# Order of the work within one edge lot of a graph-attention layer: products, one-hots, transposes, register loads and the block copy

### What is the reference?

```python
N, C, HEADS, E = 6250, 256, 4, 206250            # edges with both directions and self loops
xn = _layernorm(x)
Wh = (xn @ W.T + b).reshape(N, HEADS, HEAD_DIM)
alpha_src = einsum('nhd,hd->nh', Wh, a_src); alpha_dst = einsum('nhd,hd->nh', Wh, a_dst)
e = leaky_relu(alpha_src[idx_i] + alpha_dst[idx_j], 0.2)
ex = exp(e - segment_max(e, idx_i)[idx_i])
out = segment_sum((ex / denom[idx_i]) * Wh[idx_j], idx_i)      # per node i over its edges
x = x + out + _L0_mix_ref(xn[None], ...)[0]      # linear attention + MLP, dense
x = x + _L0_ffn_ref(_layernorm(x)[None], ...)[0] # shared MLP + 2 of 4 experts, dense
return x
```

### Which lines change?

TensorE loads the block numbers and the PSUM bank numbers of a lot into registers at the start of the lot, ahead of its semaphore waits. Its transposes for the lot two ahead move from before the sums to inside them, before the last of the four groups. VectorE's one-hots for the lot two ahead move from between the weights and the products to behind the products. ScalarE takes the weights first, then the copy of the transposed one-hots, now of the lot one ahead instead of two ahead, then the copy of the finished block. No instruction is added or removed in a steady lot.

```diff
-            def by_node(it, l):
+            def blocks_of(n):
+                return words_of(mybir.EngineType.PE, blk[0:1, ds(n * GROUPS, GROUPS)], NB - 1)
+
+            def by_node(it, l, blocks):
                 n = number(it, l)
                 pe.wait_ge(s_ot, n + 1)
                 wait_freed(pe, s_scored, n)
-                blocks = words_of(mybir.EngineType.PE, blk[0:1, ds(n * GROUPS, GROUPS)], NB - 1)
                 for tile in range(TILES):
...
-            def sums(it, l):
+            def sums(it, l, banks_of):
                 n = number(it, l)
-                banks_of = words_of(mybir.EngineType.PE, lots[0:1, ds(n, 1), 0:GROUPS + 1]
-                                    .rearrange("a l w -> a (l w)"), 1)
                 pe.wait_ge(s_cp, n + 1)
                 zero(ds(banks_of[GROUPS], 1))
                 for g in range(GROUPS):
+                    if g == GROUPS - 1:
+                        transposes(*after(it, l, 2))
                     pe.wait_ge(s_mul, n * GROUPS + (g + 1))
...
             def lot(it, l, piece):                               # TensorE
-                by_node(*after(it, l, 1))
-                transposes(*after(it, l, 2))
+                n = number(it, l)
+                blocks = blocks_of(number(*after(it, l, 1)))
+                banks_of = words_of(mybir.EngineType.PE, lots[0:1, ds(n, 1), 0:GROUPS + 1]
+                                    .rearrange("a l w -> a (l w)"), 1)
+                by_node(*after(it, l, 1), blocks)
                 piece(2 * l)
-                sums(it, l)
+                sums(it, l, banks_of)
                 piece(2 * l + 1)
...
             def lot(it, l, piece):                               # ScalarE
+                weights(it, l)
+                turned_out(*after(it, l, 1))
                 block_out(it, l)
-                weights(it, l)
-                turned_out(*after(it, l, 2))
                 piece(2 * l)
                 piece(2 * l + 1)
...
             turned_out(0, 0)                                     # ScalarE, ahead of the lots
-            turned_out(0, 1)
...
             def lot(it, l, piece):                               # VectorE
                 weigh(it, l)
-                select(*after(it, l, 2))
                 piece(2 * l)
                 dve.wait_ge(s_p, number(it, l) + 1)
                 for g in range(GROUPS):
                     product(it, l, g)
+                select(*after(it, l, 2))
                 piece(2 * l + 1)
```

More of the change, by code:

```diff
@@ L1186, in _ @@
             transposes(0, 0)
-            by_node(0, 0)
+            by_node(0, 0, blocks_of(0))
             transposes(0, 1)
```

### What did one profiled run look like?

One profiled execution on the slowest core, in us unless ns is written; L12 is line 12 of the kernel. 1 busy time (PEld: TensorE's weight loads), 2 busy tenths in 40 slices (PEclk: granted clock), 3 DMA queues, 4 the chain that ended last, 5 costly groups with the idle time before them and its releaser, 6 DMA issues.

```text
span 3117.0 us, 40701 instructions
## 1 busy us (share of the span) xinstructions
PE 2181.7 (70%) x10817; PEld 1529.3 (49%) x10818; DVE 1882.2 (60%) x3946; ACT 792.2 (25%) x1396; POOL 2160.0 (69%) x2141
## 2 busy tenths in 40 slices
PE   1001984177778787787977879778778787787877
PEld 0000552155555555555655556555555555555554
DVE  8998552265664656666566664656655656666463
ACT  6000442022222222222222222222222222222222
POOL 1008777677777777777777777777777777777770
PEclk6555997588989988989889898889989988989988
DMA  6000221434344444444444444444444444444462
GB/s 188 0 0 13 75 74 41 96 101 119 96 103 124 102 111 116 104 123 103 115 110 104 122 102 124 102 103 123 102 106 124 102 117 108 105 123 103 123 91 29
DMA packets 271584, 306.05 MB, mean 98 GB/s; under 512 B 164258, under 2 KB 210856, under 8 KB 271080
## 3 DMA queue, kind: packets, MB, share of 16 engines
q0 software_dynamic: 97760, 251.60, 30.9%
q1 hardware_dynamic: 140098, 18.08, 3.9%
q10 hardware_dynamic: 33480, 33.36, 3.4%
HBM read 276.25 MB, written 26.62 MB: 97 GB/s over the span
## 4 chain that ended last, share of the span: by engine, by line
PE 50%; DVE 14%; issue 8%; POOL 6%; ACT 2%; DMA 1%; ACTq 0%; DVEq 0%; POOLq 0%; SPq 0%; another core or an unknown queue 0%
PE sum_banks L1027 26%; PE f_banks L1042 9%; POOL gathered L965 6%; DVE onehot L1430 5%; PE turned L999 3%; PE f_banks L1161 2%; DVE gathered L1451 2%; PE f_banks L1086 1%; PE sum_banks L1015 1%; PE f_banks L1067 1%; PE f_banks L1162 1%; DVE he L1579 1%; DVE he L1582 1%; PE f_banks L1068 1%; ACT onehot_t L1202 1%
## 5 line engine op out<-in xcount | busy, mean ns | idle before, releaser
L965 POOL DMA_INDIRECT gathered<-table,col x1872 | 1898.4, 1014 | 572.9 <-issue 563.2
L1027 PE MATMUL sum_banks<-gathered,onehot 128*128 128x260 f32 x3744 | 1070.5, 449 | 105.7 <-DVE gathered L1451 104.4
L1027 PEld LDWEIGHTS sum_banks<-gathered,onehot 128*128 128x128 f32 x3744 | 824.8, 226 | 298.1 <-issue 133.0
L1451 DVE TENSOR_TENSOR gathered<-gathered 128x512 f32<-128x512 f32 x936 | 591.4, 692 | 50.6 <-ACT gathered L1206 47.8
L1430 DVE TENSOR_TENSOR onehot<-iota_row,col 128x1024 f32<-128x1024 f32 x236 | 288.9, 1225 | 448.4 <-PE sum_banks L1027 448.0
L290 POOL DMA_INDIRECT edge_list<-payload,pos x244 | 249.9, 1024 | 293.4 <-DVE pos L411 216.5
L1202 ACT COPY onehot_t<-turned 128x1024 bf16<-128x1024 bf16 x236 | 238.6, 1011 | 332.5 <-PE turned L999 330.2
L1216 ACT COPY acc<-sum_banks x234 | 87.8, 375 | 915.4 <-PE sum_banks L1027 700.0
L999 PE MATMUL turned<-ident_bf,onehot 128*128 128x128 bf16 x1888 | 157.7, 231 | 165.6 <-DVE onehot L1430 165.5
L999 PEld LDWEIGHTS turned<-ident_bf,onehot 128*128 128x128 bf16 x1888 | 115.3, 103 | 183.7 <-DVE onehot L1430 145.6
L1009 PE MATMUL scores<-t,onehot_t 128*128 x1880 | 100.1, 175 | 122.0 <-DVE scored L1439 82.0
(11 more groups left out here) (322 smaller groups left out, 2564.0 us busy)
## 6 DMA issues: line engine op xcount, KB each, us to landing
gathered<-table,col POOLq DMA_INDIRECT x1872
xn_batch<-xn ACTq DMA_DIRECT2D x13, 512.0 KB, 4.3
x_all<-in_x SPq DMA_DIRECT2D x1, 6144.0 KB
x_batch<-in_x ACTq DMA_DIRECT2D x12, 512.0 KB
out<-xf ACTq DMA_DIRECT2D x12, 512.0 KB
edge_list<-xn_all SPq DMA_DIRECT2D x2, 2176.0 KB, 14.1
edge_list<-payload,pos POOLq DMA_INDIRECT x244
col<-edge_list SPq DMA_DIRECT2D x236, 8.0 KB, 2.1
```

The lines of the kernel that those rows point to most:

```text
L965: g.indirect_dma_start(gathered[:, l, t, :], None, sh["table"], bass.IndirectOffsetOnAxis(ap=col[l][:, t // G, t % G, 0:1], axis=0)).then_ ...
L1027: last = t.matmul(sum_banks[:, ds(banks_of[g], 1), 0:TB].rearrange("p a w -> p (a w)"), onehot[:, l % 3, g * G + k, :], gathered[:, l, g * ...
L1451: v.tensor_tensor(value, value, gathered[:, l, tiles, C:TB].unsqueeze(3).broadcast_to([P, G, H, HD]), ALU.mult).then_inc(s_mul, 1)
```

### What were the times without the change?

| what | us |
|---|---|
| median of 3 runs (lowest to highest) | 3115.51 (3113.76 to 3115.69) |
| the profiled execution: span | 3117.0 |
| busy: TensorE matmul / weight load | 2181.7 / 1529.3 |
| busy: VectorE / ScalarE / GpSimd | 1882.2 / 792.2 / 2160.0 |

### Did it help?

New time over old: 1.0107, so slower.

| what | before | after |
|---|---|---|
| median of the timed runs, us | 3115.6 | 3148.98 (3147.39 to 3152.83) |
| ratio to before, 95% interval | 1 | 1.0107 (1.0092 to 1.0121) |
| profiled execution: span, us | 3117.0 | 3145.6 |
| mean granted TensorE clock (share of full speed) | 0.847 | 0.822 |

The change made the kernel 33 us slower.

A forecast was written before the change was run, and what follows sets the result against it. GpSimd's gather queue was taken to set the edge stage. Half of 9.7 us of waits plus one 1.23 us one-hot ahead of the last lot's products gave about 6 us of gain: 3107 us, range 3070 to 3128.

The forecast's parts named there:

- GpSimd's queue of gathers sets the edge stage: Edge stage: 1872 gathers and the idle before them bound the time, 2471 us without a break; the engines behind keep up.
- TensorE's lot should shorten by 1 to 2 us, and it moves nothing that the gathers wait for: TensorE in each lot: 1 to 2 us shorter, but most comes back as longer waits for gathered rows.
- 9.7 us: GpSimd's idle before gathers beyond the fixed 0.3 us gaps: at most waits for freed buffers; half counted as gain.
- The length of a gather is the open term: GpSimd's gathers: 0.95 us undisturbed, 120 us of delays in all; shifted phase against VectorE may change this by some tens of us.
- The strongest way to be slower: 0.15 us more delay a lot, 3150 us: VectorE's one-hots and products meet a gather issue in each of 234 lots; slower as a whole had chance 0.19.

### Why was the prediction wrong?

The main cause of the 33 us, as the profile accounts for them: GpSimd waits for finished sums (41.9 us against 9.5 us before), and the last gather starts 29.0 us later. These waits come from ScalarE's copy of the transposed one-hots. The change makes it one lot ahead instead of two, so it waits in ScalarE's order behind the pieces of the lot before and behind the weights, and TensorE, which needs it before its own piece, waits 295 us for it (3.4 us before). Three measurements show this. With the copy two lots ahead again, and all else as changed, TensorE's waits for it fell to 49 us and GpSimd's waits for sums to 14.8 us. With one gather fewer in each lot, so that the chain of the engines and not the gathers' queue sets most of the time, the order before took 3077 us, the changed one 3127 us, and the changed one with the copy two lots ahead again 3096 us. And ScalarE's part alone, put on the kernel before, took 3299 us. But with all eight gathers, putting the copy back gains nothing (3148 us): the gathers then get longer, and the reason for that is not shown.

- **"GpSimd's queue of gathers sets the edge stage": half right.** The queue ran almost without waits before, and that was read as slack on all other engines. With seven gathers a lot instead of eight the queue is about 285 us shorter (one gather of 1.25 us in each of 228 lots), but the time of the order before fell by only 41 us (3117.8 to 3076.7). So the chain of the engines needed only 41 us less than the queue, 1.3% of the time. VectorE's 59 us of waits for gathered rows had hinted at that in the profile: the slack was of that order, not of hundreds of us.
- **"TensorE's lot should shorten by 1 to 2 us, and it moves nothing that the gathers wait for": this is the step that failed.** The plain lots did shorten, by 4.4 us in six (40.2 to 35.8). Four lots, three with feed-forward pieces and the one behind them, got 9.9 us longer (57.5 to 67.4). The prediction followed the order on TensorE and VectorE and never asked what ScalarE's copy, now one lot ahead, stands behind. The engines then fell more than the five lots behind that the buffers allow, and GpSimd waited for sums: 600.9 us of idle time before gathers instead of 572.9, and a last gather 29.0 us later. Of the idle time that is not the fixed gap between two issues the prediction had 9.7 us and counted on half of it going; it grew to 42.2 us.
- **The waits cost clock as well.** In one batch of the changed kernel TensorE idles 2.35 us for the copy; up to the end of that wait the granted clock was 1.00 (the upper level, 2.4 GHz), and the 24 gate matmuls of the feed-forward layer behind it have 0.50 (1.2 GHz). They take 5.91 us in each of 12 batches; before, they took 3.46 to 3.50 us in nine of the 12. Over the 12 batches that is 70.9 against 45.6 us. With seven gathers a lot they took 46.2 us in the order before, 70.9 in the changed one, and 51.6 with the copy two lots ahead again. So these matmuls alone grew by 24.7 us where the time grew by 50, and fell by 19.3 where it fell by 30.5. The Trainium skill ("TensorE: Matmul & The Clock Gate", Part 1) says that the array's clock falls to 1.2 GHz when it has been idle; the granted clock here agrees as to the two levels. No run had the waits without the lower clock, so what the clock itself costs of the 50 us isn't settled.
- **"The length of a gather is the open term": right as a mechanism, without a part in the 33 us.** Nearly all of the delay lies with gathers that began inside a VectorE operation with two inputs in SBUF: before the change, 150 of 237 that began inside the one-hots took over 1.00 us, and these 237 were longer by 86.4 us in sum; none of 790 that began while VectorE ran nothing took over 0.97 us. (Where two VectorE operations overlap, a gather is counted with the earlier one.) The Trainium skill ("GPSIMD Engine Reference", Key points) says that GpSimd shares its SBUF interfaces with VectorE and contends with operations with two SBUF inputs; the trace agrees. The change moved delays from the one-hots (86.4 to 60.7 us) to the products (13.4 to 41.3 us), and the sum stayed: 1899.4 us of gathers against 1898.4.
- **"The strongest way to be slower: 0.15 us more delay a lot, 3150 us": the right time by the wrong way.** This rival put VectorE's one-hots and products against a gather in every lot. The time was 3149 us, but the gathers grew by 1 us in sum, and the waits for sums made the loss: that the times meet is chance.
- **Why taking the late copy away gained nothing with eight gathers.** The kernel with the copy two lots ahead again took 3148 us, like the changed one. With seven gathers a lot it takes 30 us less than the changed order (3096 against 3127 us), and with eight GpSimd hardly waits for sums (14.8 us), but its gathers took 1921.5 us. The gathers' sum rose by 22.1 us over the changed kernel and their waits fell by 21.7. Most of the rise, 17 us, lies with gathers that began inside the one-hots (60.7 to 77.7 us). The same was seen with the copy one lot ahead but before the weights: 12.4 us of waits for sums, 1927.2 us of gathers, 3151 us. In both, the gathers' delays brought the time back to that of the changed kernel once the waits were gone; why the delays rise, and whether it is by chance by just that much, wasn't tried.
- **What stays open:** 19.6 us of the 50 remain with the copy two lots ahead again (3096.3 against 3076.7 us with seven gathers). They may lie in ScalarE's wait for the transposes ahead of its second piece, in the clock, or in VectorE's 20.4 us of waits for gathered rows, of which the order before has none; no run parts them. Nor was the new order of TensorE and VectorE run with ScalarE's order of before.

### What carries over to other kernels?

When an engine in the profile never waits, look at how long the others wait for it: that sum, here 59 us of 3117, says how much they may lose, at most, before they set the time (here 41 us, by the kernels with one gather fewer). In a change of order, follow each result through the in-order queue of every engine that makes it, above all when its lookahead is cut from two rounds to one: it then stands behind whatever that engine does for the round before. Shorten the suspected queue (one gather fewer) to time the chain behind it, instead of arguing from busy shares, and look whether any wait for the queue is left.

### What did the runs show of the hardware?

- An indirect gather of 128 rows takes 0.95 us and 0.30 us to the next one; when it begins inside a one-hot or a product, VectorE operations with two SBUF inputs, and is delayed, it mostly ends 0.82 us after that operation does, and takes up to 2.0 us. With one-hots made by eight operations with one SBUF input each, directly ahead of the products, single gathers took up to 3.5 us: the longest began in these one-hots and ended 0.82 us after the last of the four products behind them.
- Operations with one SBUF input were expected to cause no delay. In the changed order 113 of 225 gathers that began inside a tensor-scalar one-hot (0.30 us) took over 1.00 us; the delays were 8.6 us in sum, about 0.08 us each.
- A wait of 2.35 us on TensorE was followed by 24 small matmuls at a granted clock of 0.50 that took 2.45 us more than at 1.00 (5.91 against 3.46 us): as much again as the wait.
